# Projection of an attention layer: moments, inverse roots and loads spread over the quads, memsets on GpSimd, narrow sums in pairs

## The chip, the cores and the metric

The kernel runs on one core of a Trainium2 chip. The metric is the device time of one execution in microseconds (us). TensorE (PE) multiplies matrices, VectorE (DVE), ScalarE (ACT) and GpSimd (POOL) work element by element, and SyncE (SP) issues the DMAs.

## The reference

x is 8 x 1024 x 256 (8192 tokens), with 16 heads of 16 features and a feed-forward of 704.

```
mu, var = mean and variance of x over its 256 features
xn = (x - mu) / sqrt(var + 1e-6) * ln_g + ln_b
q, k, v = xn @ w_qkv.T + b_qkv                       # 16 heads x 16
p = softmax(where(causal, q @ k.T / 4, -inf) / 0.1)
p = p * clip(sigmoid(xn @ w_ent.T + b_ent), 0.1, 2)   # one gate per key token
x = layernorm(x + (p @ v @ w_out.T + b_out) * 0.1)
# feed-forward; both operands of each product first quantised to FP4 in blocks of 16
h = silu(fp4(x) @ fp4(w_gate).T) * (fp4(x) @ fp4(w_up).T)
x = layernorm(x + fp4(h) @ fp4(w_down).T)
```

## The kernel before, in words

Three stages follow each other: `project`, `attention`, `feed_forward`. Each engine has its own instruction list, written out in order; semaphores tie the lists together. All DMAs are issued by SP, in the order of its list; an issue that must wait holds all behind it.

**Projection.** The tokens are 16 quads of 512 tokens (`NQ`), each of four tiles of 128 (`TT`). x stays in `attn`. For each quad n:

- VectorE makes the `moments` (four `bn_stats`), `aggregate`s them to mean and variance, and `factors` makes the inverse root and its product with the mean: a chain of 12 links (`ROOT_LINKS`) on tiny tiles and one operation more, each link waiting for the one before. `STATS` says at which quad this is done for which later quads: at 0 for 2 and 3, at odd n for n + 3 and n + 4. The moments stand between the value sums, the chain at the quad's end, and the next quad's `gates` after it.
- GpSimd normalises (`norm`, L557), TensorE transposes (L635, `turn`), ScalarE scales by ln_g and ln_b into `xnT`.
- TensorE makes four qk tiles (`ft` 0 to 3, L662, eight instructions a pair of tiles, 3.60 us). ScalarE writes the leading bf16 part (L611), VectorE the rest (`rest_of`, L491), GpSimd splits the rest in two further parts (`split`, L563 and L566). The rest of tile ft waits until the split of tile ft - 2 is done, for there are two rest buffers. SP stores the parts to `qk_parts` (`store_qk`, 8 DMAs a quad). There are two sets of parts, so ScalarE waits for the stores of quad n - 2.
- TensorE makes four value tiles (L673) in two banks; each is summed with the bias by VectorE (`values`, L498) and its last column is exponentiated by ScalarE (L619), after which the bank is free: value tile t waits for the gate of tile t - 2. `gates` (L481 to L483) turns the exponentials into the gate, `gated` (L601) multiplies the values by it.

So a quad has eight slots, `ft` 0 to 3 and the value tiles 4 to 7. Beside this, part of the attention runs ahead: the "pieces", products of q and k of the first group of heads (L274), whose row maxima VectorE takes with a mask (`reduce_bank`, L302). 60 pieces of the first two groups are laid over quads 4 to 15 by `FIRST_PIECES` and `first_pieces`, after each slot's main work. In this stage they share one PSUM bank, so each waits for the reduction of the one before. They need the packed operands `qp` and `kp` (96 rows: 6 combinations of parts of 16 features), loaded from `qk_parts` by `load_packed` in 12 DMAs a group; `LOADED = 2` groups are loaded at the head of quad 2. Rows 96 to 98 of `kp` are set to 1 by a memset, and so are columns of `vg`.

x is loaded ahead: quads 0 and 1, the weights of the projection, quads 2 to 5, and at the end of quad n quad n + 5.

**Attention.** 32 groups (8 batches x 4 groups of 4 heads). A group has 12 steps: q chunk 0 with key tiles 0 to 3 (512, 384, 256 and 128 wide), q chunk 1 with key tiles 0 to 7 (five of 512, then 384, 256 and 128). Wide steps are two units, narrow ones (2, 3, 10, 11) one. Per unit TensorE makes `scores` (L880, and L883 for the mask) in one of two slots, ScalarE exponentiates (L938) into one of `RING = 4` buffers. `sums_of` (L899) multiplies by the values, fp32, four heads in four column tiles of 32, accumulating in one bank. The sum of a step stands behind the scores of the next step. Around the scores stand the 38 pieces of the next group, in `BANKS = 3` banks by `BESIDE`: one piece ahead of the unit's scores, the others behind. A piece waits for the reduction of the piece three before it. `SETS` is a list of sets of steps whose sums are issued together; here each set is one step.

VectorE reduces the pieces, GpSimd splits the maxima, TensorE turns them (L281), ScalarE copies them (L291), and SP writes them as three rows of `qp` (`load_maxima`, L264); the first scores of a group wait for these (`m_in`). In seven groups (the third of each batch but the last) VectorE and GpSimd also quantise a seventh of the feed-forward weights `wraw`.

At the head of this stage SP waits for all stores, releases the others (`left`), loads groups 2 and 3 (L231), values, and the weights of the feed-forward in five DMAs (L816 to L818), and only then begins with the groups' own DMAs: the outputs of q chunk 0 (L785), then the maxima of the next group. GpSimd sets the ones of `kp` 2 and 3 (L981) and two pads of `wraw` (L985).

## Time and profile before

| what | us |
|---|---|
| median of 3 runs | 1881.13 (1879.16 to 1881.75) |
| profiled execution | 1878.37 |
| its span, first to last instruction | 1876.5 |
| projection, attention, feed-forward end at about | 248, 1190, 1876 |

The profile is of one execution. A row of a timeline merges like instructions that follow each other; matmul ends are modelled, so the step from one matmul's start to the next one's is the safer measure of what it costs. "Granted clock" is TensorE's clock as a share of full speed. Idle time of an engine in square brackets is followed by what ended it.

### The profile page before, as it was taken

What the parts mean: (1) busy time and instruction counts of PE and PEld (TensorE: products, weight loads), DVE (VectorE), ACT (ScalarE), POOL (GpSimd) and SP (SyncE); (2) the same over time, 40 slices, a digit from 0 to 9 for tenths busy, and PEclk for the clock granted to TensorE, in tenths of its full rate; (3) what the DMA queues carried; (4) which work ended last, traced back from release to release, by engine and by line L of the source; (5) the groups of instructions that cost most, each with busy time, mean ns of one, the idle gap of its engine ahead of it and who ended that gap; (6) DMA issues with size and microseconds to landing.
All of it is one profiled execution on the core that took longest, in us unless ns stands there. A gap on an engine that the chain in (4) does not pass through costs nothing. (4 is left out here: it accounts for less than half of the span.)

```text
span 1876.5 us, 31195 instructions
## 1 busy us (share of the span) xinstructions
PE 1752.5 (93%) x10436; PEld 926.3 (49%) x10436; DVE 1490.6 (79%) x4727; ACT 953.4 (51%) x1300; POOL 615.4 (33%) x733
## 2 busy tenths in 40 slices
PE   5899989999999999999999999669999999999997
PEld 3455533334343343433434333346666666666665
DVE  6577777888888898888988885268888888888876
ACT  3445455666666666666666667423433334333331
POOL 4666630001011010110101101156465554555543
PEclk9999999999999999999999999789999999999998
DMA  5966684454545545545353541100001000010001
GB/s 148 243 187 195 161 175 74 70 89 79 93 81 81 92 76 92 86 76 95 74 91 76 86 66 35 54 32 12 23 23 45 22 22 22 22 45 22 11 12 34
DMA packets 141794, 141.76 MB, mean 76 GB/s; under 512 B 52704, under 2 KB 106080, under 8 KB 141664
## 3 DMA queue, kind: packets, MB, share of 16 engines
q1 hardware_dynamic: 141664, 140.12, 36.7%
q8 instruction: 70, 1.15, 0.3%
q14 instruction: 60, 0.49, 0.1%
HBM read 87.89 MB, written 42.99 MB: 70 GB/s over the span
## 5 line engine op out<-in xcount | busy, mean ns | idle before, releaser
L302 DVE CUSTOM_DVE_ANT_0 masked<-mx,future 128x512 bf16<-128x512 f32 (+3 forms) x1464 | 745.7, 553 | 125.3 <-PE mx L274 115.5
L938 ACT ACTIVATE pt<-st 128x1024 f32<-128x1024 f32 (+2 forms) x640 | 579.8, 941 | 329.7 <-PE st L883 260.0
L880 PE MATMUL st<-qp,kp 99*128 99x512 bf16 (+3 forms) x1536 | 397.7, 329 | 10.1 <-issue 5.1
L274 PE MATMUL mx<-kp,qp 96*128 96x512 bf16 (+3 forms) x1464 | 389.5, 330 | 14.2 <-DVE mneg L302 7.4
L899 PE MATMUL oo<-pt,vg 128*32 128x512 f32 (+3 forms) x3072 | 329.0, 500 | 0.1
L274 PEld LDWEIGHTS mx<-kp,qp 96*128 96x128 bf16 x1464 | 126.4, 97 | 311.9 <-DVE mneg L302 225.4
L883 PE MATMUL st<-identb,future 128*128 128x128 bf16 x1024 | 197.1, 221 | 0.0
L880 PEld LDWEIGHTS st<-qp,kp 99*128 99x128 bf16 x1536 | 145.2, 98 | 95.5 <-ACT pt L938 24.2
L323 POOL CAST mparts<-mneg 128x32 bf16<-128x32 f32 x32 | 6.7, 209 | 562.6 <-DVE mneg L311 554.4
L1311 PE MATMUL psum<-wdT,hT 128*128 128x256 f32 (+1 forms) x768 | 190.4, 390 | 0.0
L1288 PE MATMUL psum<-wgT,xqT 128*128 128x352 f32 x512 | 165.5, 466 | 14.2 <-DVE h L1562 6.6
L1453 POOL TENSOR_TENSOR h<-h,hi 128x704 f32<-128x704 f32 x64 | 112.6, 1759 | 169.2 <-DVE hi L1507 128.5
L1311 PEld LDWEIGHTS psum<-wdT,hT 128*128 128x128 f32 (+1 forms) x768 | 141.2, 191 | 48.1 <-issue 21.7
L1288 PE MATMUL psum<-wuT,xqT 128*128 128x352 f32 x512 | 162.4, 460 | 0.0
L302 DVE DVE_READ_ACCUMULATOR2_ANT mneg<- 128x1 f32 x1536 | 127.2, 83 | 0.0
L1461 POOL TENSOR_TENSOR hq<-h,hs 128x704 f32<-128x704 f32 x64 | 89.9, 1404 | 107.7 <-DVE h L1512 107.7
L1373 ACT ACTIVATE sg<-psum 128x704 f32<-128x704 f32 x64 | 48.4, 757 | 150.3 <-PE psum L1288 150.3
L1288 PEld LDWEIGHTS psum<-wuT,xqT 128*128 128x128 f32 x512 | 97.7, 191 | 54.6 <-issue 0.7
L1288 PEld LDWEIGHTS psum<-wgT,xqT 128*128 128x128 f32 x512 | 92.6, 191 | 61.3 <-DVE h L1562 8.7
L883 PEld LDWEIGHTS st<-identb,future 128*128 128x128 bf16 x1024 | 101.4, 99 | 39.5 <-issue 1.8
L662 PE MATMUL ps<-xnT,wqk 128*128 128x512 f32 x256 | 119.8, 606 | 1.0 <-ACT xnT L594 1.0
L899 PEld LDWEIGHTS oo<-pt,vg 128*32 128x32 f32 x3072 | 61.5, 108 | 118.8 <-issue 104.8
(122 smaller groups left out, 2041.9 us busy)
## 6 DMA issues: line engine op xcount, KB each, us to landing
qk_parts<-parts SPq DMA_DIRECT2D x128, 192.0 KB, 2.8
qp<-qk_parts SPq DMA_DIRECT2D x192, 128.0 KB, 5.4
kp<-qk_parts SPq DMA_DIRECT2D x192, 128.0 KB, 7.5
attn<-in_x SPq DMA_DIRECT2D x16, 512.0 KB, 4.9
v_gated<-vp SPq DMA_DIRECT2D x16, 512.0 KB, 2.7
vraw<-v_gated SPq DMA_DIRECT2D x32, 256.0 KB, 5.8
attn<-oT SPq DMA_DIRECT2D x256, 32.0 KB
rs<-inverse_sums SPq DMA_DIRECT2D x32, 256.0 KB
```

Of the source, the lines that this page charges most:

```text
L274: mm = pe.matmul(bank[:, at:at + w], env["qp"][g][0:ROWS, j, qt * P:(qt + 1) * P], env["kp"][g][0:ROWS, j, k0:k0 + w], start=True, stop=True)
L302: dve.tensor_tensor_reduce(out=env["masked"][:, bank_of(e), at:at + w], in0=bank[:, at:at + w], in1=mask, scale=-1.0, scalar=-MASKED, op0= ...
L662: mm = pe.matmul(qk_bank(n, ft)[:], wqk[:, k, ft * P:(ft + 1) * P], xnT[:, u, k], start=(k == 0), stop=(k == KH - 1))
L880: mm = pe.matmul(at, kp[g][0:ROWS + MROWS, j, kt * P:(kt + 1) * P], qp[g][0:ROWS + MROWS, j, q0:q0 + w], start=True, stop=not diag)
L883: mm = pe.matmul(at[:, 0:P], future[:, 2 * QUAD - P:], identb[:], start=False, stop=True)
L899: mm = pe.matmul(OO[32 * j:32 * j + 32, at:at + w], vg[:, G % VRING, kt, 32 * j:32 * j + 32], pt[:, s % RING, j, 0:w], start=(kt == 0), st ...
L938: act.activation(pt[:, s % RING, heads[0]:heads[-1] + 1, 0:w], unit(u), ACT.Exp, scale=EXP_SCALE).then_inc(exp_done, 1)
L1288: mm = pe.matmul(psum[:, bank + part, 0:HALF], xqT[:, k, t * P:(t + 1) * P], w[:, k, part * HALF:(part + 1) * HALF], start=(k == 0), stop= ...
L1311: mm = pe.matmul(psum[:, MIX + t % 2, 0:H], hT[0:rows, t % 2, k * P:(k + 1) * P], wdT[0:rows, k], start=(k == 0), stop=(k == IT - 1))
L1373: act.activation(sg[:, t % 2].rearrange("p (a c) -> p a c", a=2), psum[:, GATE:GATE + 2, 0:HALF], ACT.Silu).then_inc(silu_ready, 1)
L1453: pool.tensor_tensor(blocks(h[:, v]), blocks(h[:, v]), spread(hi[:, v], NB), ALU.mult).then_inc(hy_ready, 1)
L1461: pool.tensor_tensor(blocks(hq[:, half, t, 0:I]), blocks(h[:, v]), spread(hs[:, v], NB), ALU.mult).then_inc(hq_ready, 1)
```

## The change

It does these things, in `project` unless said otherwise:

- **Pieces**: `FIRST_PIECES` begins at quad 5 instead of 4, with 4 to 6 a quad instead of 7 and 2 by turns up to quad 11.
- **Packed loads**: `LOADED = 3`. They go out in halves of six DMAs (q or k of a group), between the stores of tiles 1 and 2 of quads 2, 3, 6, 7, 8, 9. The first values are loaded at quad 4. The weights of the feed-forward go out one DMA a quad, at quads 10 to 14. Group 3 is loaded within group 0 of the attention.
- **x**: quads 2 to 7 are loaded at the start, and quad n + 7 at the end of quad n.
- **VectorE**: moments of quads 2 and 3 are made before the loop. In the loop `beside` puts, at even quads, one `bn_stats` ahead of each slot's work (eight, for quads n + 4 and n + 5); at odd quads, the aggregates in slot 0 and one link of the chain ahead of and one behind each slot's work; quad 0 has both. The gates come after the first slot's moment or aggregates. `stats` becomes a ring.
- **GpSimd**: the memsets of `kp` and `vg` move from VectorE to GpSimd. Group 0's `kp` and `vg` ahead of `norm(0)`; those of `kp` 1 and 2, and the pads of `wraw`, between `norm(1)` and the first split.
- **Attention**: `SETS` joins adjacent steps whose widths sum to under 512: (2, 3) and (10, 11). The sum of step 1 now stands behind the scores of step 3, that of (2, 3) behind those of step 4, that of 9 behind those of 11, and (10, 11) behind those of the next group's step 0.

```
-LOADED = 2
-FIRST_PIECES = {4: 7, 5: 2, 6: 7, 7: 2, 8: 7, 9: 2, 10: 6, 11: 2, 12: 6, 13: 7, 14: 6, 15: 6}
-SETS = [(s,) for s in range(NSTEP)]
+LOADED = 3
+FIRST_PIECES = {5: 5, 6: 4, 7: 6, 8: 4, 9: 6, 10: 4, 11: 6, 12: 6, 13: 7, 14: 6, 15: 6}
+NARROW = [(s, s + 1) for s in range(NSTEP - 1) if STEPS[s][3] + STEPS[s + 1][3] < QUAD]
+SETS = sorted([(s,) for s in range(NSTEP) if not any(s in t for t in NARROW)] + NARROW)
...
-STATS = {0: (2, 3), **{n: (n + 3, n + 4) for n in range(1, NQ - 4, 2)}}
+PACKED_AT, VALUES_AT, WEIGHTS_AT = (2, 3, 6, 7, 8, 9), 4, 10
...
-                for n in range(2, 6):
+                for n in range(2, 8):
                     load(n)
...
                     if n == 2:
                         for u in range(2):
                             sp.wait_ge(qk_out[u], 16 * QK_DMAS)
-                        for k in range(LOADED):
-                            load_packed(sp, env, 0, k)
-                        for u in range(2):
-                            sp.wait_ge(v_out[u], 16)
-                        load_values(sp, env, 0)
                     for ft in range(FT):
                         store_qk(n, ft)
-                    if 0 < n + 5 < NQ and n:
-                        load(n + 5)
+                        if ft == 1 and n in PACKED_AT:
+                            load_packed_part(sp, env, 0, *divmod(PACKED_AT.index(n), 2))
+                    if n and n + 7 < NQ:
+                        load(n + 7)
+                    if n == VALUES_AT:
+                        for u in range(2):
+                            sp.wait_ge(v_out[u], 16)
+                        load_values(sp, env, 0)
+                    if WEIGHTS_AT <= n < WEIGHTS_AT + W_DMAS:
+                        load_weights(sp, env, n - WEIGHTS_AT)
...
+                def beside(n, slot, behind):
+                    if n % 2 == 0 and n + 5 < NQ and not behind:
+                        moment(n + 4 + slot // TT, slot % TT)
+                    if n % 2 and n + 4 < NQ and slot == 0 and not behind:
+                        aggregate(n + 3)
+                        aggregate(n + 4)
+                    links = range(2 * slot + behind - 1, 2 * slot + behind)
...
+                    if n == 0 or (n % 2 and n + 4 < NQ):
+                        for k in links:
+                            if k <= ROOT_LINKS:
+                                factor(batch_of(n + 3) if n else 2, k)
...
                 for n in range(NQ):
-                    if n:
-                        gates(n - 1)
                     for ft in range(FT):
                         early_maxima(n, ft)
+                        beside(n, ft, False)
+                        if n and ft == 0:
+                            gates(n - 1)
                         rest_of(n, ft)
+                        beside(n, ft, True)
...
                     for t in range(TT):
+                        beside(n, FT + t, False)
                         values(n, t)
                         early_maxima(n, FT + t)
-                        if t < len(ahead):
-                            moments(ahead[t])
-                    for m in ahead:
-                        aggregate(m)
-                    if ahead:
-                        factors(batch_of(ahead[-1]))
+                        beside(n, FT + t, True)
...
+                ones_of(0)
+                pool.wait_ge(env["ones"], 1)
+                for g in range(VRING):
+                    pool.memset(env["vg"][:, g]..., 1.0).then_inc(env["ones"], 1)
+                pool.wait_ge(env["ones"], 1 + VRING)
                 norm(0)
                 norm(1)
+                pool.wait_ge(xn_ready, TT * 2)
+                for g in range(1, LOADED):
+                    ones_of(g)
+                pool.wait_ge(env["ones"], LOADED + VRING)
+                for m in range(2):
+                    pool.memset(env["wraw"][IREST:, (m + 1) * IT * H - H:(m + 1) * IT * H], 0.0
+                                ).then_inc(env["padded"], 1)
+                pool.wait_ge(env["padded"], 2)
...
-                for g in range(LOADED, NG):
-                    load_packed(sp, env, 0, g)
                 load_values(sp, env, 1)
-                for m, w in ((0, env["w_gate"]), (1, env["w_up"])):
...
-                    if G and G - 1 + NG < NGROUP:
-                        sp.wait_ge(pv_done, NSET * G)
+                    if G - 1 + NG < NGROUP:
+                        if G:
+                            sp.wait_ge(pv_done, NSET * G)
                         load_packed(sp, env, b + (k + NG - 1) // NG, (k + NG - 1) % NG)
```

## Rows read from the trace of the kernel before

**Rows 1.** The page's first part: busy us (share of the span) and instructions of each engine.
```profile
PE 1752.5 (93%) x10436; PEld 926.3 (49%) x10436; DVE 1490.6 (79%) x4727; ACT 953.4 (51%) x1300; POOL 615.4 (33%) x733
```

**Rows 2.** Busy time by stretch, two groups of heads; granted clock, DMA share, GB/s last.
```profile
346.00:374.72 28.72, 28.64 (x227) 11.72 (x225) 24.68 (x98) 18.90 (x23) 1.67 (x6) 1.00 0.53 75
...
285.31:315.65 30.34, 30.25 (x226) 12.12 (x227) 23.61 (x92) 19.08 (x23) 1.67 (x6) 0.94 0.50 72
```

**Rows 3.** Timeline of TensorE, projection: start us, us, instruction, [idle before <-releaser].
```profile
33.82 3.60 PE L662 MATMUL ps<-xnT,wqk 128*128 128x512 f32 x8
...
61.77 3.60 PE L662 MATMUL ps<-xnT,wqk 128*128 128x512 f32 x8
...
71.87 1.14 PE L673 MATMUL ps<-wve,xnT 128*128 128x257 f32 x4 [0.45 <-ACT gate L619]
...
74.48 3.60 PE L662 MATMUL ps<-xnT,wqk 128*128 128x512 f32 x8
...
86.52 0.61 PE L274 MATMUL ps<-kp,qp 96*128 96x512 bf16 x1 [5.64 <-DVE mneg L302]
...
95.97 3.60 PE L662 MATMUL ps<-xnT,wqk 128*128 128x512 f32 x8
...
205.39 3.60 PE L662 MATMUL ps<-xnT,wqk 128*128 128x512 f32 x8
```

**Rows 4.** Timeline, SP's queue and VectorE, at quads 2 to 4.
```profile
74.33 0.62 SPq L413 DMA_DIRECT2D attn<-in_x  x1
...
79.46 1.40 DVE L462 BATCH_NORM_STATS2 stats<-attn 128x6 f32<-128x256 f32 x4 [6.31 <-DMA attn<-in_x]
```

**Rows 5.** Timeline, SP's queue and TensorE, where the second group of heads begins.
```profile
280.30 1.81 SPq L264 DMA_DIRECT2D qp<-mT  x3
...
285.31 0.59 PE L880 MATMUL st<-qp,kp 99*128 99x512 bf16 x1 [5.07 <-issue]
```

**Rows 6.** Timeline, TensorE and VectorE, narrow steps of one group of heads.
```profile
604.44 0.60 PE L274 MATMUL mx<-kp,qp 96*128 96x512 bf16 x2
...
604.97 0.85 PE L899 MATMUL oo<-pt,vg 128*32 128x384 f32 x8
...
606.09 0.08 DVE L302 DVE_READ_ACCUMULATOR2_ANT mneg<- 128x1 f32 x1
...
606.98 0.64 PE L899 MATMUL oo<-pt,vg 128*32 128x256 f32 x8
...
607.55 0.39 PE L274 MATMUL mx<-kp,qp 96*128 96x512 bf16 x1
...
609.41 0.43 PE L899 MATMUL oo<-pt,vg 128*32 128x128 f32 x8
...
609.77 0.39 PE L274 MATMUL mx<-kp,qp 96*128 96x512 bf16 x1
```

**Rows 7.** Timeline of the start: SP's queue, VectorE, GpSimd.
```profile
0.75 0.99 SPq L413 DMA_DIRECT2D attn<-in_x  x2
...
10.52 1.34 DVE L462 BATCH_NORM_STATS2 stats<-attn 128x6 f32<-128x256 f32 x4
...
19.51 2.16 POOL L557 TENSOR_SCALAR xn<-attn,rstd,nmr 128x256 f32<-128x256 f32 x4 [2.29 <-DVE nmr L474]
...
29.78 0.75 DVE L491 SCALAR_TENSOR_TENSOR rest<-ps,bqk,parts 128x512 f32<-128x512 f32 x1 [0.96 <-ACT parts L611]
```

**Rows 8.** Timeline, GpSimd and VectorE, at the gates of quad 2.
```profile
63.12 1.16 POOL L566 TENSOR_TENSOR parts<-rest,parts 128x512 bf16<-128x512 f32 x1
...
63.31 0.99 DVE L483 TENSOR_SCALAR gate<-gate 128x4 f32<-128x4 f32 x1
```

**Rows 9.** By line or tile: count, duration ns min/median/max, first and last start, forms; landing.
```profile
L981 POOL MEMSET kp<- x2: 3506/3506/3507, 250.5 to 254.0; 3x4096 bf16 x2
...
L1512 DVE SCALAR_TENSOR_TENSOR h<-hm,h x64: 891/893/1961, 1249.1 to 1852.0; 128x704 f32<-128x704 f32 x64
...
DMA to landing us min/median/max: 3.9/6.9/8.8
```

More of the change, by code:

```diff
@@ L177, in build @@
                 env[name] = sb(name, shape, dt, c)
[L178 removed]
+            for name in ("wraw_in", "padded", "ones", "v_in", "v_spread", "piece_ps", "piece_max", "mneg_ready", "split_step", "parts_ready",
                          "mT_ps", "mT_ready"):
@@ L225, in load_packed @@
 def load_packed(sp, env, b, k):
-    g = k % NG
-    for dst, parts, w in ((env["qp"][g], Q_PARTS, 0), (env["kp"][g], K_PARTS, 1)):
-        for r, part in enumerate(parts):
-            src = env["qk_d"][bass.ds(b * NG + k, 1), w, part].rearrange("o (j d) t -> (o d) j t", d=HD)
-            sp.dma_start(dst[r * HD:(r + 1) * HD], src).then_inc(env["qk_in"][g], 16)
+    for w in range(2):
+        load_packed_part(sp, env, b, k, w)
 def turned_quad(attn, quad, k):
@@ L333, in spread_values, with load_packed_part, load_weights @@
                      env["vraw"][:].rearrange("p t (j d) -> p t j d", d=HD)).then_inc(env["v_spread"], 1)
-STATS = {0: (2, 3), **{n: (n + 3, n + 4) for n in range(1, NQ - 4, 2)}}
 BATCHES = ((0, 1), (1, 2)) + tuple((n, n + 2) for n in range(2, NQ, 2))
+W_DMAS = 5
+PACKED_AT, VALUES_AT, WEIGHTS_AT = (2, 3, 6, 7, 8, 9), 4, 10
+def load_packed_part(sp, env, b, k, w):
+    g = k % NG
+    dst, parts = ((env["qp"][g], Q_PARTS), (env["kp"][g], K_PARTS))[w]
+    for r, part in enumerate(parts):
+        src = env["qk_d"][bass.ds(b * NG + k, 1), w, part].rearrange("o (j d) t -> (o d) j t", d=HD)
+        sp.dma_start(dst[r * HD:(r + 1) * HD], src).then_inc(env["qk_in"][g], 16)
+def load_weights(sp, env, i):
+    wraw, m = env["wraw"], i // 2
+    if m == 2:
+        sp.dma_start(wraw[:, 2 * IT * H:].rearrange("p (n i) -> p n i", i=I),
+                     env["w_down"].rearrange("(n p) i -> p n i", p=P)).then_inc(env["wraw_in"], 16)
+        return
+    w = env[("w_gate", "w_up")[m]]
+    v = wraw[:, m * IT * H:(m + 1) * IT * H].rearrange("p (n h) -> p n h", h=H)
+    if i % 2 == 0:
+        sp.dma_start(v[:, 0:IT - 1], w[0:(IT - 1) * P].rearrange("(n p) h -> p n h", p=P)).then_inc(env["wraw_in"], 16)
+    else:
+        sp.dma_start(v[0:IREST, IT - 1], w[(IT - 1) * P:I]).then_inc(env["wraw_in"], 16)
 def project(nc, env):
@@ L458, in _, with moment @@
             def _(dve):
+                def moment(n, t):
+                    if t == 0:
+                        dve.wait_ge(x_in[n], 16)
+                        if n >= SRING // TT:
+                            dve.wait_ge(mean_done, TT * n - SRING + TT)
+                    t += TT * n
+                    dve.bn_stats(stats[:, t % SRING, :], attn[:, t]).then_inc(stats_done, 1)
                 def moments(n):
-                    dve.wait_ge(x_in[n], 16)
-                    for t in range(TT * n, TT * (n + 1)):
-                        dve.bn_stats(stats[:, t, :], attn[:, t]).then_inc(stats_done, 1)
+                    for t in range(TT):
+                        moment(n, t)
                 def aggregate(n):
@@ new lines, in beside @@
+                def beside(n, slot, behind):
[5 more added lines that the diff above has]
+                    links = range(2 * slot + behind - 1, 2 * slot + behind)
+                    if slot == 0 and not behind:
+                        links = ()
+                    if slot == 2 * TT - 1 and behind:
+                        links = ()
+                    if n == 0 or (n % 2 and n + 4 < NQ):
+                        for k in links:
+                            if k <= ROOT_LINKS:
+                                factor(batch_of(n + 3) if n else 2, k)
@@ L982, in _ @@
                 pool.wait_ge(ones, NG + VRING)
-                for m in range(2):
-                    pool.memset(wraw[IREST:, (m + 1) * IT * H - H:(m + 1) * IT * H], 0.0).then_inc(padded, 1)
-                pool.wait_ge(padded, 2)
                 i = 0
```

66 lines of the change are left out of this document (40 added, 26 removed).

## The prediction

> **What bounds the kernel now.** I read the busy table first: TensorE is busy for 93% of the span, VectorE for 79% [rows 1]. A share over the whole span says little about a stage. The change touches the first two stages, the projection (to 248 us) and the attention (to 1190 us). The second view is the busy time by stretch, for one plain group of heads in the attention: TensorE is busy for 28.64 of 28.72 us, VectorE for 24.68 [rows 2]. TensorE bounds that stage, and VectorE has a seventh to spare on average. Third, the timeline of TensorE through the projection, read from one quad's first qk matmul to the next [rows 3]: quad 3 takes 12.7 us (61.77 to 74.48), quads 1 and 2 together 27.95, quad 4 takes 21.5. In that quad TensorE stands 5.64 us behind a reduction of VectorE. The timeline of VectorE gives the reason [rows 4]: it stands 6.31 us at the moments of quad 7, waiting for x, whose load SP issued only at 74.33, behind the 24 loads of two packed groups. Fourth, the hand-over to the second group of heads [rows 5]: SP issues the three DMAs of that group's maxima only at 280.30, behind packed loads and weights, and TensorE stands 5.07 us until 285.31. Last, one stretch of the attention around the narrow steps [rows 6].
>
> **The change, part by part.**
>
> *x and the packed loads.* x is loaded eight quads ahead instead of six, before the first packed load, and 36 packed DMAs go out in sixes over quads 2, 3 and 6 to 9. An issue costs SP under 0.5 us, so six add some 3 us to a queue whose quad lasts over 12; the stores behind them have two quads until their buffer is wanted. I count them as hidden. The wait of 6.31 us goes. Quad 4 also loses its seven pieces of the maxima (0.22 us each on TensorE, the step from one matmul to the next) and the slow clock behind the stand.
>
> *Quad length afterwards.* Quad 3 has two stands of TensorE at its value matmuls, 0.45 and 0.50 us, the first at 71.87 [rows 3]; without them a quad is 11.75 us of TensorE work. The first stand is a chain: last qk matmul, ScalarE's part, VectorE's rest, VectorE's value sum, ScalarE's gate. Whatever the change puts on VectorE inside this chain lengthens the stand. In even quads that is one moment (0.33 us, as 1.34 us for four [rows 7]): 0.45 + 0.33 = 0.8, while the second stand (two sets of four moments at once) goes. An even quad without pieces: 12.5 us.
>
> *Links between GpSimd's work.* Before, the 13 operations of an inverse root ran in one burst at a quad's end, in which GpSimd was mostly idle. Now one stands ahead of, and one behind, the work of each slot, beside GpSimd's splits and normalisations. The rows show what that can cost: a 128x4 tensor_scalar of VectorE that usually takes 0.17 us took 0.99, from 63.31 to 64.30, while GpSimd's subtraction ran from 63.12 to 64.28 [rows 8]; and in the last stage an operation with two inputs in SBUF is 0.89 us at the median and 1.96 at most [rows 9]. The Trainium skill (SBUF — State Buffer, Who interferes with whom) says that such operations of VectorE share a port pair with GpSimd and that the later one is blocked for the whole of the other's instruction; by that rule, the trace agrees, all 13 links are exposed. With no blocking at all an odd quad would be 12.4 us. With it, two links lie in the chain of the first stand while GpSimd runs normalisations of 0.55 us each: I take 1.0 us more in the stand than before, 11.75 + 1.45 = 13.2 us. The bounds are 0.1 us a link (12.4) and half a GpSimd operation for each of the six links among the values (about 14).
>
> *The sum for quads 1 to 4.* 13.2 + 12.5 + 13.2 + 12.5 = 51.4 against 95.97 - 33.82 = 62.15 [rows 3]: -10.8.
>
> *Quads 5 to 12.* Pieces: 41 instead of 34, mostly six in the odd quads, which now also carry the links. Odd: 13.2 + 1.3 for pieces + 0.1 = 14.6 (14.4 for quad 5 with five); even, four pieces: 12.5 + 0.9 + 0.1 = 13.5. Quad 12 has six pieces and neither moments nor links, 11.75 + 1.3 + the old first stand = 13.4. Sum: 14.4 + 3 x 13.5 + 3 x 14.6 + 13.4 = 112.1, against 205.39 - 95.97 = 109.4 [rows 3]: +2.7. Quads 13 to 15 hold nothing that changed.
>
> *The start.* VectorE's memsets (two of kp, two of vg) go to GpSimd. x was issued at 0.75 and the quickest load took 3.9 us, so moments can begin at 4.7, not 10.52 [rows 7, 9]: 5.8 us, less about 0.9 for three tensor_scalars that meet GpSimd's memsets. But GpSimd now sets two more kp (3.51 us each [rows 9]) and two small pads of wraw (0.3 each) behind norm(1) and ahead of the first split: 7.6 us. Norm(1) ended at 21.67 [rows 7], now about 16.8; memsets to 24.4; two splits of 1.85 (0.62, the 1.16 of [rows 8], and a gap) to 28.1, and only then may rest(0,3) run. It ran at 29.78 [rows 7] and the quad ended at 33.82, 4.0 us later. With 0.6 for links and moments the quad ends at 32.7 instead of 33.82: -1.1. Without the memsets it would be nearly 5: they eat most of the early start.
>
> *Hand-over to the second group of heads.* Two groups' loads and the weights are gone from the head of SP's queue; one group (12 DMAs, under 6 us) remains and is out at 257, long before the maxima are ready (about 268). The 5.07 us go, and with them the slow clock of the group behind: 30.34 us at a granted clock of 0.94 against 28.72 at 1.00 [rows 2]. -6.7. If the clock is not given back, -5.1.
>
> *Narrow sums in pairs.* The sums of steps 2 and 3, and of 10 and 11, are now issued together. Separate, they cost 0.57 us (256 wide: 606.98 to 607.55) and 0.36 (128 wide: 609.41 to 609.77), each with about 0.09 of idle array before it [rows 6]. By the width four rounds of columns make 0.43 and 0.21, so each block holds some 0.15 of lead. One block instead of two: 0.93 instead of 1.10 us, 0.17 saved, 62 to 64 times, 10.9 us. The Trainium skill (TensorEngine Tiling (Array Packing), Key Properties) says that changing the tiling mode drains TensorE; 10.9 us is what that rule promises here, and the rows agree with the lead.
>
> But the pair is not free. The sum of step 9 (from 604.97) used to stand between the pieces. Now the pieces of step 11 follow those of step 10 at once, and only three banks hold pieces: the sixth of this run may start when VectorE has reduced the third. VectorE works without a gap here and ends that one at 606.17 [rows 6]; its times do not move, since what feeds it does not. TensorE would come to the sixth piece at 604.66 (the third's start) + 0.22 + 0.22 + 0.47 for step 11's scores + 0.22 = 605.8 and waits to 606.22: 0.4 us, and another 0.1 at neighbours. Net at each group's end 0.49 - 0.17 = +0.32. At steps 2 and 3 VectorE is less behind: a wait of 0.09, net -0.1. All groups' rows have the same spacing, except that in the seven groups with weight quantisation VectorE already holds TensorE up just behind, which takes the delay in. 24 x 0.32 - 31 x 0.1 = +4.6. The bounds are -10.9 (no wait) and +8 (31 x 0.32 less a little).
>
> **The sum.** -1.1 - 10.8 + 2.7 - 6.7 + 4.6 = -11.3 us. Profiled execution: 1878.37 - 11.3 = 1867.1; the median of the runs lies 2.8 above it, so 1869.9.
>
> **The rivals.**
> *A, no contention and no ring wait (25%).* Links at 0.1 us hide, quads 1 to 12 gain some 5 us more, the pairs give 5 to 10.9 in place of +4.6. Speaks for it: TensorE bounds the attention. Against: VectorE's unbroken run at the narrow steps [rows 6]. Between 1854 and 1862.
> *B, the gain is eaten (10%).* Odd quads at 14.5 to 15 and the first split later still: the projection gains nothing, the hand-over gives 6.7, the pairs cost 5. About 1879, no change that can be told. It includes the case that the packed loads, though spread, hold up the stores.
> *C, slower (6%).* The ring of three banks. VectorE needs some 25 us of a group's 28.7, in lumps. If the wait is not 0.49 but over 1.1 us a group, because a late piece meets the next lump, the pairs cost more than the 20 us that decide (16 gained elsewhere and 4 of measurement): 1.3 us a group is 40 - 11 = 29, less 16: 1894.
> *D, smaller gain than forecast (9%),* -4 to -7 us: the start gains nothing and the clock does not come back. About 1875.
>
> **How the numbers follow.** The forecast has 50%: 1870, its own range 1864 to 1874. A takes the lower side; the range reaches to 1857 on that side, where its pairs give half of what they could, and to 1877 above, which takes in D. A measurement of this kernel tells about 0.2% (4 us) from no change: 1877 to 1885 is "same". Faster: the forecast, A and D, 84%. Same: most of B, 9%. Slower: 7%.
>
> **What would show it.** Quad 4 about 12.5 us and no wait of moments for a DMA; no stand between the first two groups of heads, and the second at 28.7 to 29. VectorE's small operations in the odd quads with a maximum near 1 us and a mean well over 0.17. GpSimd's memsets between norm(1) and the first split. In the attention a wait of about 0.4 us for VectorE ahead of the last piece of step 11, and groups of 28.9 to 29.0 us; groups of 28.4 would mean A, over 29.4 C. I am wrong if the links cost nothing, or if TensorE finds another way past the third bank.

## The result, and the profile after

The changed kernel takes 1850.71 us (median of four runs, 1850.16 to 1853.92) against 1880.84 for the kernel before in the same session: a ratio of 0.9848, 95% interval 0.9826 to 0.9870. It is faster by 1.5%, where 0.6% was forecast, and 6 us below the lower end of the range, 1857. The profiled execution took 1850.69 us, span 1848.9, against 1878.37 and 1876.5: 27.6 us of span to account for, by the views that were shown of the kernel before.

The page's busy table [rows 1]:
```profile
PE 1733.9 (94%) x10436; PEld 937.5 (51%) x10436; DVE 1485.2 (80%) x4723; ACT 958.7 (52%) x1300; POOL 622.9 (34%) x737
```
TensorE does the same 10436 matmuls in 18.6 us less of busy time: part of the gain is not a stand (idle time of TensorE) removed but a faster clock and the leads of narrow blocks.

Timeline of TensorE, projection [rows 3]:
```profile
31.28 3.79 PE L758 MATMUL ps<-wve,xnT 128*128 128x257 f32 x8 [4.69 <-ACT gate L704]
34.87 4.28 PE L747 MATMUL ps<-xnT,wqk 128*128 128x512 f32 x8
...
60.24 3.60 PE L747 MATMUL ps<-xnT,wqk 128*128 128x512 f32 x8
...
71.13 2.00 PE L758 MATMUL ps<-wve,xnT 128*128 128x257 f32 x8 [1.24 <-ACT gate L704]
72.97 3.59 PE L747 MATMUL ps<-xnT,wqk 128*128 128x512 f32 x8
...
85.24 3.60 PE L747 MATMUL ps<-xnT,wqk 128*128 128x512 f32 x8
...
197.74 1.45 PE L747 MATMUL ps<-xnT,wqk 128*128 128x512 f32 x3
```
Quad 0 ends at 34.87, 1.05 us later than before. Quads 1 to 4 take 85.24 - 34.87 = 50.37 us (62.15 before, 51.4 forecast): quad 3, with links, 12.73, quad 4 12.27. Quads 5 to 12 take 197.74 - 85.24 = 112.5 (109.4 before, 112.1 forecast). The granted clock is 0.50 from 29.41, within the stand of 4.69 us, to 36.24: the last value matmuls of quad 0 and the first qk matmuls of quad 1 run at half speed (3.79 and 4.28 us by the rows).

Timeline of GpSimd at the start, norm(1), the two kp memsets, the pads, the first split:
```profile
14.56 2.16 POOL L624 TENSOR_SCALAR xn<-attn,rstd,nmr 128x256 f32<-128x256 f32 x4 [2.29 <-DVE nmr L514]
16.78 6.98 POOL L637 MEMSET kp<- 3x4096 bf16 x2
23.82 0.59 POOL L653 MEMSET wraw<- 64x256 f32 x2
24.50 0.62 POOL L630 TENSOR_SCALAR parts<-rest 128x512 bf16<-128x512 f32 x1
```
The memsets end at 24.41, as forecast. VectorE's rest of tile 3 and first value sum:
```profile
28.70 0.74 DVE L562 SCALAR_TENSOR_TENSOR rest<-ps,bqk,parts 128x512 f32<-128x512 f32 x1
...
30.52 0.41 DVE L569 TENSOR_TENSOR vp<-ps,bv 128x256 f32<-128x256 f32 x1
```
The rest of tile 3 runs at 28.70, behind the second split, where 28.1 was forecast. But two links and a moment stand between it and the value sum, which begins 1.82 us after it (0.67 before, 29.78 to 30.45), and TensorE goes on at 31.28, 0.07 us later than before.

Groups of instructions of VectorE in the projection: busy us, mean ns of one, idle before. The links of the inverse root, first before:
```profile
L217 DVE TENSOR_TENSOR rw<-rstd 128x8 f32<-128x8 f32 (+1 forms) x27 | 4.5, 165 | 0.9
...
L214 DVE TENSOR_SCALAR rw<-rw 128x8 int32<-128x8 int32 (+1 forms) x9 | 1.8, 199 | 0.3
```
and after:
```profile
L524 DVE TENSOR_TENSOR rw<-rstd 128x8 f32<-128x8 f32 (+1 forms) x27 | 10.3, 380 | 0.5
L520 DVE TENSOR_SCALAR rw<-rw 128x8 int32<-128x8 int32 (+1 forms) x9 | 9.4, 1045 | 0.2
```
The means of these two rose 2.3 and 5 times; the other links rose 1.2 to 2.0 times. The 1045 ns hold one operation of 3.44 us beside a memset of GpSimd; the other eight took 0.34 to 0.96 us.

Windows [rows 2]: the second group of heads, a plain one, one that inverts sums.
```profile
270.38:299.05 28.67, 28.36 (x226) 12.09 (x225) 24.28 (x98) 19.12 (x23) 1.67 (x6) 1.00 0.50 76
329.17:357.84 28.67, 28.36 (x227) 12.10 (x225) 24.27 (x98) 19.12 (x23) 1.67 (x6) 1.00 0.44 75
357.84:387.63 29.79, 28.54 (x227) 12.10 (x225) 24.99 (x99) 19.12 (x23) 1.67 (x6) 1.00 0.52 78
```
The stand between the first two groups [rows 5] is gone, and the second runs at the full clock (1.00, 0.94 before). A plain group is 0.05 us shorter, where 0.2 to 0.3 longer was forecast.

Timeline of TensorE at the narrow steps [rows 6], from a group at the same place:
```profile
590.60 0.39 PE L272 MATMUL mx<-kp,qp 96*128 96x256 bf16 x2
591.21 0.39 PE L272 MATMUL mx<-kp,qp 96*128 96x256 bf16 x2 [0.22 <-DVE mneg L300]
591.53 0.85 PE L976 MATMUL oo<-pt,vg 128*32 128x384 f32 x8
...
594.18 0.86 PE L976 MATMUL oo<-pt,vg 128*32 128x256 f32 x16
```
The wait at the ring of three banks stands where it was forecast, ahead of step 11's last piece: 0.22 us idle by this row, 0.39 by its start against an unhindered step.

One place was not in the forecast at all: every fourth group begins a new batch, and in it VectorE takes the reciprocal of the previous batch's softmax sums, which a DMA brings. The window of one such group before:
```profile
958.90:991.67 32.77, 30.41 (x226) 12.20 (x225) 25.40 (x99) 18.91 (x23) 1.67 (x6) 0.95 0.47 71
```
and the timeline in it:
```profile
975.90 0.38 SPq L794 DMA_DIRECT2D packed_sums<-sums  x1
...
983.13 0.95 DVE L1008 RECIPROCAL packed_sums<-packed_sums 128x128 f32<-128x128 f32 x1 [2.35 <-DMA packed_sums<-sums]
```
SP issues the load at 975.90, the reciprocal starts at 983.13 after 2.35 us of waiting, and the group takes 32.77 us, at a granted clock of 0.95, in place of 28.72. Waits of VectorE for this landing (us in total, times, longest), before:
```profile
DVE packed_sums L1008 <- DMA packed_sums<-sums: 5.6, 4, 2.3
```
and after:
```profile
DVE packed_sums L1081 <- DMA packed_sums<-sums: 2.5, 3, 1.3
```
The seven groups of this kind take 210.17 us before and 203.64 after (from one group's first score matmul to the next's, added up).

Where the 27.6 us came from: projection -7.65; first two groups of heads 66.87 to 58.10, -8.8; inverting groups -6.5; 14 other plain groups -0.8; seven groups with weight quantisation 212.5 to 210.8, -1.7; the last two groups (24.25 and 23.37 to 23.63 and 22.95) -1.0; last stage -1.1; quads 13 to 15 and the way to the attention -0.2. "Projection" is here the time up to the end of quad 12. Rounding leaves a tenth or two.

### The profile page after: what moved, and what is told of

The parts are those of the page before. It is cut to its first block and busy times, and to the rows that moved or that the text cites. A ratio compares the mean times of both kernels' runs of the same rounds, so it can differ in the third digit from the quotient of the medians.

```text
span 1848.9 us, 31210 instructions
## 1 busy us (share of the span) xinstructions
PE 1733.9 (94%) x10436; PEld 937.5 (51%) x10436; DVE 1485.2 (80%) x4723; ACT 958.7 (52%) x1300; POOL 622.9 (34%) x737
## 3 DMA queue, kind: packets, MB, share of 16 engines
q8 instruction: 70, 1.15, 0.3%
## 5 line engine op out<-in xcount | busy, mean ns | idle before, releaser
L300 DVE CUSTOM_DVE_ANT_0 masked<-mx,future 128x512 bf16<-128x512 f32 (+3 forms) x1464 | 733.8, 552 | 123.5 <-PE mx L272 115.9
L272 PE MATMUL mx<-kp,qp 96*128 96x512 bf16 (+3 forms) x1464 | 381.6, 328 | 18.3 <-DVE mneg L300 12.5
L976 PE MATMUL oo<-pt,vg 128*32 128x512 f32 (+3 forms) x3072 | 314.0, 496 | 0.7 <-ACT pt L1015 0.7
L272 PEld LDWEIGHTS mx<-kp,qp 96*128 96x128 bf16 x1464 | 121.8, 97 | 314.9 <-DVE mneg L300 223.0
L1635 DVE TENSOR_TENSOR h<-sg,psum 128x704 f32<-128x704 f32 x64 | 56.8, 888 | 78.0 <-ACT sg L1446 61.8
```

What stands on the lines that cost most here:

```text
L272: mm = pe.matmul(bank[:, at:at + w], env["qp"][g][0:ROWS, j, qt * P:(qt + 1) * P], env["kp"][g][0:ROWS, j, k0:k0 + w], start=True, stop=True)
L300: dve.tensor_tensor_reduce(out=env["masked"][:, bank_of(e), at:at + w], in0=bank[:, at:at + w], in1=mask, scale=-1.0, scalar=-MASKED, op0= ...
L976: mm = pe.matmul(OO[32 * j:32 * j + 32, at:at + w], vg[:, G % VRING, kt, 32 * j:32 * j + 32], pt[:, s % RING, j, 0:w], start=(kt == 0), st ...
L1635: dve.tensor_tensor(h[:, v].rearrange("p (a c) -> p a c", a=2), sg[:, v].rearrange("p (a c) -> p a c", a=2), psum[:, UP:UP + 2, 0:HALF], A ...
```

## The experiments

Fifteen kernels ran, three or four at a time on one chip, beside shared runs of the kernel before (their median in brackets). Ratios are to those.

**The pairs, out of the changed kernel (a_single) and, by the reverse of this edit, into the one before (b_pairs).**
```diff
-NARROW = [(s, s + 1) for s in range(NSTEP - 1) if STEPS[s][3] + STEPS[s + 1][3] < QUAD]
-SETS = sorted([(s,) for s in range(NSTEP) if not any(s in t for t in NARROW)] + NARROW)
+SETS = [(s,) for s in range(NSTEP)]
```


> The changed kernel with every sum on its own again (SETS of single steps), all else as changed. What the profile of the changed kernel shows is a plain group of heads at 28.67 us with pairs against 28.72 in the kernel before. Theory 1 (waits cancel: the pair saves 0.17 us of lead twice a group, gives 0.39 us back to the third bank at the group's end, and spares some 0.15 us of waits on ScalarE): without pairs 28.72 us a group, the kernel 1 to 4 us slower than the changed one. Theory 2 (the prediction's: pairs cost 0.25 us a group): without pairs 4.6 us faster. Theory 3 (each pair saves its whole lead): 10 us slower, groups of 29.0.

> The kernel before with nothing changed but the narrow sums in pairs. Theory 1: plain groups 28.67 instead of 28.72 us, the groups with weight quantisation 30.1 instead of 30.35, the kernel 1 to 4 us faster than before. Theory 2: plain groups near 28.97, 4.6 us slower. Theory 3: 28.4, 10.9 us faster.

Without the pairs (a_single): 1858.14 us (1856.28 to 1859.19), ratio 0.9871 [0.9849, 0.9892]. The kernel before with pairs: 1874.92 (1868.99 to 1881.33), ratio 0.9964 [0.9947, 0.9981] (1880.09). The second says that pairs are worth 5.2 us (1880.09 less 1874.92). The first says 7.4 by the medians of two chips (1850.71) and 4.3 by the two ratios. By the trace a plain group goes from 28.72 to 28.67, a weight group from 30.35 to 30.12, the last two from 47.6 to 46.6: with the inverting groups' own 0.05 each some 4 us. The rest lies in the inverting groups: 208.6 in the one without pairs, 201.5 in the one with, which led to the next two.

**The reciprocal, three slots later (a_invert18, b_invert18).**
```diff
-        INVERT_AT = 15
+        INVERT_AT = 18
```


> The changed kernel with VectorE's inversion of the sums three units later (INVERT_AT 18 instead of 15). In the two profiles the load of the packed sums landed 4.1 to 7.3 us after its issue, and VectorE waits whenever it lands over about 5 us after it; one wait of 2.35 us made its group 4.05 us longer. Theory A (landing scatter): no wait is left, all seven groups that invert are within 0.2 us of plain groups, and the changed kernel becomes about 2.5 us faster. Theory B (the waits are harmless or return elsewhere): no difference.

> The kernel before with INVERT_AT 18. Its profile has four such waits, 5.6 us, in groups 12, 20, 24 and 28, which are 8.9 us longer than plain ones together. Theory A (landing scatter, the same in both kernels on average): 4 to 9 us faster than before, and the distance to the changed kernel with the same edit is about 21 to 23 us, what the projection, the hand-over and the pairs give. Theory B (the change itself keeps the load from landing late): before gains 9 us and the changed kernel nothing. Theory C (harmless): no difference.

After: 1852.72 us (1851.83 to 1853.46), 0.9842 [0.9821, 0.9863]. Before: 1876.03 (1871.27 to 1882.85), 0.9976 [0.9962, 0.9991]. VectorE waits for no landing in either, but the work now meets another lump: in the changed kernel an inverting group takes 28.98 us and the one behind it 29.06, both over 28.67, so nothing is gained; in the kernel before the seven groups fall from 210.2 to 201.7 (28.82 each) and their followers rise by 0.4 each, -5.6 net. The wait was real, and it is worth more in the kernel before.

**The long memsets of GpSimd, in chunks of a quarter, one behind the splits of each of quads 1 to 8 (a_memset_chunks).**
```diff
-                for g in range(1, LOADED):
-                    ones_of(g)
...
+                    if 0 < n <= 2 * GH:
+                        g, j = divmod(n - 1, GH)
+                        pool.memset(env["kp"][g + 1][ROWS:ROWS + MROWS, j], 1.0).then_inc(env["ones"], 1)
```


> The changed kernel, with the two long kp memsets of GpSimd (3.51 us each, between the normalisation of quad 1 and the first split) cut into eight of a quarter's size, one behind the splits of each of quads 1 to 8. Theory of the prediction (the memsets eat the early start): quad 0's end comes down from 34.87 us by 5 to 6 us, less what eight operations of 0.9 us on GpSimd cost quads 1 to 8 (up to 0.3 us each): 2.5 to 5.5 us faster than the changed kernel, about 1846 us. Rival (TensorE's 4.69 us stand in quad 0 has another cause, the split chain itself or VectorE's links): quad 0 keeps its end within 1 us and the time stays at 1850.

1846.08 us (1844.85 to 1848.54), 0.9824 [0.9798, 0.9849] (1879.68). TensorE's timeline in quad 0:
```profile
27.24 1.14 PE L761 MATMUL ps<-wve,xnT 128*128 128x257 f32 x4 [1.29 <-ACT gate L707]
28.89 1.14 PE L761 MATMUL ps<-wve,xnT 128*128 128x257 f32 x4 [0.52 <-ACT gate L707]
```
The stand of 4.69 us is one of 1.29, and quad 0 takes 15.26 us in place of 20.26. The projection ends at 231.53 in place of 236.38: the two memsets cost 5 us here, where the forecast had them eat some 4 (nearly 5 less 1.1). The clock is granted in full from 17.90 to 92.99, so the gain is of two kinds: 2.9 us less of stand, and the half clock that no longer follows it (quad 1, too, takes 12.43 in place of 13.12). Against the kernel before, quad 0 ends 3.95 us earlier (29.87).

**One piece moved out of the wait at the ring (a_piece_moved); quad 15 gets one piece fewer with it.**
```diff
-BESIDE = [2, 1, 2, 1, 3, 2, 1, 1, 2, 1, 2, 2, 2, 2, 2, 2, 2, 2, 3, 3]
+BESIDE = [3, 1, 2, 1, 3, 2, 1, 1, 2, 1, 2, 2, 2, 2, 2, 2, 2, 2, 3, 2]
```


> The changed kernel, with one piece of the maxima moved from the last unit of a group (three pieces beside it, then two) to unit 0 of the next (two, then three). Theory (the ring of three banks makes TensorE wait 0.39 us at the last piece of step 11, since the pair lets step 11's pieces follow step 10's at once): the wait goes or moves behind the group's first step; if it goes, a plain group takes 28.3 to 28.4 us in place of 28.67 and the kernel is 8 to 12 us faster, about 1840. Rival (VectorE's lump of reductions only meets the next piece a step later): the wait reappears at unit 0, a plain group stays within 0.05 us of 28.67 and the time at 1850.

1847.21 us (1844.96 to 1852.55), 0.9830 [0.9803, 0.9857]. Window of a plain group:
```profile
329.00:357.56 28.56, 28.36 (x227) 12.07 (x225) 24.27 (x98) 19.22 (x23) 1.67 (x6) 1.00 0.45 76
```
Neither theory's number: 0.11 us shorter, where 0.3 to 0.4 or nothing was expected. TensorE's waits for VectorE's maxima fall from 12.5 us (47 of them) to 7.2 (17), so the wait of the ring was real and cheap to avoid, but a group gained only 0.11 of its 0.39 us. What takes the rest was not followed up. The reciprocal comes 0.5 us later in a group here (22.46 against 21.95), yet the landings of this execution were late enough to give inverting groups of up to 32.78.

**Parts of the change done alone in the kernel before.** In b_weights_late the five weight loads leave the head of SP's queue in the attention and stand behind the first maxima's loads:
```diff
                     if G + 1 < NGROUP:
                         load_maxima(sp, env, G + 1)
+                    if G == 0:
+                        for m, w in ((0, env["w_gate"]), (1, env["w_up"])):
...
```
In b_x_ahead SP loads x eight quads ahead:
```diff
-                for n in range(2, 6):
+                for n in range(2, 8):
...
-                    if 0 < n + 5 < NQ and n:
-                        load(n + 5)
+                    if n and n + 7 < NQ:
+                        load(n + 7)
```


> The kernel before, with the weight loads alone moved from the head of SP's queue in the attention to behind the first maxima's loads. Theory of the prediction (the second group of heads waits 5.07 us for its maxima because SP is busy with packed loads and weights): if the weights are most of it, the maxima's loads leave up to 8 us earlier, the stand of 5.07 us shrinks to 0 to 2 us, the two first groups of heads come down from 66.9 us to 59 to 62, and the kernel is 5 to 8 us faster: about 1874. Rival (the packed loads, or another thing, hold the queue): the stand stays above 4 us and the time at 1880.

> The kernel before, with x alone loaded eight quads ahead in place of six, and nothing else changed. Theory (quad 4's 21.5 to 27.9 us is VectorE's wait for x, whose load is issued behind 24 packed loads): quad 4 comes down to 13 to 16 us, the projection ends 6 to 12 us earlier, and the kernel is that much faster: 1868 to 1874. Rival (quad 4 waits for something else that the packed loads delay, the stores of qk above all): quad 4 or 5 stays at 20 us or more and the time at 1880.

Weights late: 1871.79 us (1866.19 to 1876.93), 0.9955 [0.9936, 0.9973]. Windows of the first two groups, and TensorE's timeline:
```profile
251.41:284.97 33.56, 31.52 (x219) 12.26 (x217) 24.40 (x94) 18.74 (x22) 9.26 (x10) 0.90 1.03 167
284.97:313.69 28.72, 28.63 (x226) 11.73 (x225) 24.68 (x98) 18.91 (x23) 1.68 (x6) 1.00 0.56 98
```
and
```profile
267.41 0.38 PE L274 MATMUL mx<-kp,qp 96*128 96x512 bf16 x1 [1.96 <-DMA kp<-qk_parts]
```
The stand of 5.07 us at the second group is gone (62.28 for the two in place of 66.87), and a smaller one appears: 1.96 us for a packed load that lands late while the DMA engines are full (share 1.03). In the changed kernel, where the packed loads are early too, it isn't there.

x ahead: 1870.44 us (1865.32 to 1882.02), 0.9963 [0.9942, 0.9984]. Quad 4 takes 14.23 us (21.49, or 27.9 in the profile of b_pairs), with its seven pieces and no stand over 0.6. With x early, the packed loads in their old place leave no long stand in quad 4.

**The load of the sums, issued ahead of the scatter:** in the changed kernel (a_sums_early), in the same with one-by-one sums (a_sums_single), in the kernel before (b_sums_early).
```diff
+                    if b and k == 0:
+                        load_sums(b - 1)
                     scatter(G, 0)
-                    if b and k == 0:
-                        load_sums(b - 1)
```


> The changed kernel, with SP's load of the previous batch's sums (the one whose landing VectorE's reciprocal waits for in the seven groups that invert sums) issued ahead of the scatter of that group's first half in place of behind it. Theory (these groups' excess over a plain group is the wait for a landing that comes 3.3 to 8 us after an issue at 16 to 17 us of the group, while the reciprocal wants it at 21.95 us, and nothing else): the load leaves some microseconds earlier, the waits go in all seven, the seven groups take 200.7 us in all (203.64 in the profile of the changed kernel), a plain group stays at 28.67, and the runs of this kernel lie closer together: about 1847 to 1848 us against 1850.7. Rival (the load waits on SP for the landing of the last scatter, and leaves no earlier, or it delays the scatter behind it): waits of VectorE for the sums stay at 2 us or more, or a new wait stands in their place, and the time stays at 1850.

> The same kernel with the early load of the sums, and the narrow sums one by one again. With the waits for the landings out of both, the difference between the two kernels is the price of the pairs alone. The prediction on record (pairs cost 4.6 us: a wait of 0.49 us at the bank ring less 0.17 of lead saved, in 24 groups): this one is 4.6 us faster than its sister. The theory now (the pairs save what the ring wait takes and a little more: 0.05 us in a plain group, 0.24 in a group with weight quantisation, some 1 us in the last two): this one is 3 to 4 us slower, and its seven inverting groups take 201.0 us. Rival (pairs also shorten the landing itself, so that the earlier difference of 7 us between the two was not scatter): this one is 6 to 8 us slower.

> The kernel before, with SP's load of the sums ahead of the scatter of the inverting group's first half, and nothing else changed. Theory (in the kernel before, too, the seven inverting groups' excess of 9.1 us over plain ones is the late landing of the sums, which has nothing to do with the change): the seven take 201 to 202 us in place of 210.2 and the kernel is 5 to 8 us faster than before. Rival (what held the landing up in the kernel before was something that the change removed): the load, issued earlier, still lands late, and the waits stay above 3 us in all.

a_sums_early: 1848.46 us (1847.88 to 1850.0), 0.9843 [0.9817, 0.9869]; a_sums_single: 1853.42 (1852.44 to 1855.15), 0.9872 [0.9848, 0.9895] (1876.69). Waits of VectorE for the sums in the first:
```profile
DVE packed_sums L1081 <- DMA packed_sums<-sums: 0.7, 2, 0.4
```
The load leaves SP at 12.9 to 13.9 us of the group in place of 16 to 17.4, but takes 5.5 to 9.5 us to land in place of 2.5 to 8. It now follows the twelve packed loads directly; that this is the reason is not shown. Most of the wait goes, not all, and the seven groups take 201.59 us. With this wait out of both, one-by-one sums cost 5.0 us by the medians and 3.4 by the groups of the two traces. That is the price of the pairs: a gain of 3.4 to 5, where the forecast had a loss of 4.6. b_sums_early: 1875.23 (1873.94 to 1879.88), 0.9991 [0.9979, 1.0002] (1877.59). Its seven groups take 201.73 us as expected, but its time falls by 2 us, which its interval doesn't tell from nothing, and not by 5 to 8: a miss. Its first group of heads took 38.10 us and its quad 4 24.41 (36.53 and 21.49 in the profile of before), so other scatter of this kernel may hide the gain; how much of it cannot be read from one trace.

**Either kernel once more.**

> The kernel before once more, for a second profile of it. If the late landings of the sums are scatter alone, its seven inverting groups lie anywhere between 201 and 211 us. If one-by-one sums make them systematically later than paired ones, as four profiles of either kind so far suggest (207.8 to 211.0 against 201.5 to 205.9), they take 207 us or more again. Quad 4, 21.5 to 27.9 us so far, again over 20.

> The changed kernel once more, for a second profile of it. If the difference is systematic, its seven inverting groups take under 206 us again; if it is scatter, they can take 208 to 210 as well. Quad 0 at 20.3 us, the first two groups of heads at 58 to 59.5 us and a plain group at 28.67 in either case: these are no scatter.

1877.23 us (1874.61 to 1886.97) and 1850.12 (1847.99 to 1852.86), the latter 0.9856 [0.9835, 0.9878]. The inverting groups take 209.1 and 202.7 us. Over all profiles with the load in its old place and the reciprocal at 15, five with one-by-one sums have 207.75 to 210.95 (mean 209.3), and six with pairs 201.54 to 205.89 (mean 203.8): the ranges do not meet. The reciprocal comes 0.15 us later in a group with pairs (21.95 against 21.80), and the mean landing is 5.16 us after the issue (42 landings, deviation 1.35) against 5.78 (35, 1.17). The first is by construction; why the landings should be quicker stays open, and the difference is only two standard errors.

**The links in a burst again, but for quad 0 (a_burst).**
```diff
+                    if n:
+                        links = range(ROOT_LINKS + 1) if slot == 2 * TT - 1 and behind else ()
```


> The changed kernel, with the 13 links of each inverse root of quads 1 to 11 in one burst behind the last slot of the odd quad, as they were before, and the moments still spread. Theory of the prediction (links among GpSimd's work are blocked by it, and two of them in the chain of TensorE's first stand cost an odd quad 1.0 us): the first stand of an odd quad shrinks by up to 1 us; the burst of 13 at 0.17 us lies at the quad's end, where it holds up the last reductions by up to 2 us. Odd quads 12.2 to 13.2 us without pieces if the burst hides, 0 to 5 us gained over six odd quads. Rival (the burst is what the change was right to take away: it delays the next quad's rest and value sums): odd or even quads grow by 0.5 to 2 us each and the kernel is 3 to 10 us slower.

1851.36 us (1849.92 to 1851.84), 0.9856 [0.9826, 0.9886]. Quads 1 to 4 take 54.3 us in place of 50.4, quads 5 to 12 109.1 in place of 112.5: +3.9 and -3.4. Odd quads with pieces are 1.5 to 1.7 us shorter (quad 7: 12.95 against 14.48), the even ones 0.4 to 2.0 us longer; quad 2's first stand shows where it goes:
```profile
59.55 2.68 PE L760 MATMUL ps<-wve,xnT 128*128 128x257 f32 x8 [2.12 <-ACT gate L706]
62.02 4.65 PE L749 MATMUL ps<-xnT,wqk 128*128 128x512 f32 x8
```
A part of the second row is clock: it is 0.50 from 60.73 to 64.14 behind the stand, and again from 88.03 to 91.45. So both theories were half right: the spread links cost an odd quad with pieces 1.5 to 1.7 us, more than the forecast's 1.0, and the burst costs the quads behind as much in all. Spreading the roots, by itself, is worth nothing here; what gained in quads 1 to 4 was x.

**The three mends together.** a_best has the chunks, the moved piece and the early load of the sums.

> The changed kernel with three edits together: the kp memsets in eight chunks behind the splits of quads 1 to 8, one piece moved from the last unit of a group to unit 0 of the next, and the load of the sums issued ahead of the scatter. Theory (the three act in different places, and add up): quad 0 at 15.3 us in place of 20.26, a plain group at 28.56 in place of 28.67, no waits for the sums' landing: 4.8 + 2.4 to 3.3 + 3 us below the changed kernel, about 1839 us. Rival (the reciprocal, which wants its data 0.5 us later in a group when the piece is moved, or the earlier load, brings a new wait of VectorE): an inverting group stays over 28.8 and the time above 1843.

1840.68 us (1840.12 to 1841.79), 0.9804 [0.9778, 0.9829] (1876.69). A plain group takes 28.56 us in it, the inverting groups 200.36 in all, quad 0 15.64. It beats both kernels, the changed one by some 10 us (1850.71 and 1850.12, on other chips).

## Why the prediction was wrong

The direction was right, and most of the mechanisms stood where they were put. Of the 16.3 us by which the change of the profiled span, -27.6, went past the -11.3 of the sum, 14.6 lie in two places: 8.1 in the pairs (+4.6 forecast, -3.5 by these two profiles) and 6.5 in the inverting groups.

- **Narrow sums in pairs: the step that failed.** Forecast +4.6, measured -3.4 to -5.0 (a_sums_single against a_sums_early). Its mechanism is there: the wait ahead of step 11's last piece, and the saving at steps 2 and 3 (5.34 to 5.22 us, -0.12, -0.1 forecast). "Net at each group's end 0.49 - 0.17 = +0.32" is what was mis-sized. The wait is 0.39 us. The pair of blocks takes 0.46 + 0.33 = 0.79 us, where two took 0.57 + 0.36, and one gap of 0.09 goes: 0.23 saved. The prediction's own lead of 0.15 gives that too (0.43 + 0.21 + 0.15 = 0.79); its "0.93 instead of 1.10" kept both leads. The stretch around step 11, from the piece ahead of step 10's scores to the piece behind the pair's sum, grew from 6.23 to 6.45, +0.22. And some 0.15 us of small waits for ScalarE's exponentials, which the sum did not look at, vanished between the sums of steps 3 and 4 (1.79 to 1.63 us from the piece behind the one to the other): -0.05 a group in all, where 0.32 - 0.1 was forecast. The weight groups, for whose end "VectorE already holds TensorE up" was an argument and not a row, gained 0.23 us each where 0.1 was forecast, 1.7 in all; the last two groups, where few or no pieces are left to wait for the ring, gained 1.0.
- **The inverting groups: a term that was missing.** -6.5 us of the profiled span. "All groups' rows have the same spacing" was read from plain groups. The windows of groups 4, 8, ... 28 show 28.7 to 32.8 us, 9.1 us in all above seven plain groups. That this term would shrink was no part of the sum; here the forecast missed for want of it, and part of the 6.5 is luck of the landings. In the profiles it goes with the pairs: the two of the kernel before have 210.2 and 209.1, the two of the changed one 203.6 and 202.7, b_pairs 201.5, a_single 208.6. The medians of the runs don't confirm that: the pairs give 5.2 us (b_pairs) and 4.3 to 7.4 (a_single) with these waits in, and 5.0 with them out. Whether pairs shorten the waits stays open.
- **Hand-over.** Forecast -6.7, measured -8.8. The stand of 5.07 us and the 1.6 of slow clock behind it went as said. The other 2 us lie in the first group. Windows of its first microseconds, before:
```profile
248.78:251.78 3.00, 3.00 (x12) 1.32 (x11) 1.97 (x6) 1.02 (x1) 1.27 (x1) 0.50 0.36 138
251.78:254.78 3.00, 3.00 (x16) 1.61 (x14) 1.81 (x13) 1.83 (x2) 3.00 (x2) 0.52 0.98 175
```
and after:
```profile
240.95:243.95 3.00, 3.00 (x12) 1.38 (x12) 2.01 (x6) 1.02 (x1) 1.09 (x1) 0.51 0.39 158
243.95:246.95 3.00, 3.00 (x25) 1.30 (x23) 2.24 (x12) 2.54 (x3) 2.41 (x1) 0.92 0.96 180
```
  Both kernels stand 3.86 us between projection and attention, and both come back at half clock (1.2 GHz); before it lasts 3.00 + 2.88 us, after 2.94 + 0.48. That gives back 1.2 us. It is not fixed by the change: in the profiles of a_sums_early and a_invert18 this stretch of half clock lasts 6.83 us again, and the first two groups take 59.4 in place of 58.1. Why it differs, and the remaining 0.9, stay open.
- **Quads 1 to 4.** Forecast -10.8, measured -11.8. The wait for x was the cause of quad 4's stand: b_x_ahead gives 7.3 us, and its seven pieces another 2.0. Quads 1 and 2 gave the rest. "13.2 + 12.5" were 13.12 and 12.26 for the first pair, of which 0.7 is half clock and not links, 12.73 and 12.26 for the second.
- **Quads 5 to 12.** Forecast +2.7, measured +3.1. The price of links among GpSimd's work is confirmed by their mean (165 to 380 ns) and by a_burst; "an odd quad 14.6" was 14.5 to 14.9, but quad 5, 14.4 in the forecast, took 15.67; the even ones, at 13.1 to 13.4 for 13.5, made up for it.
- **Start.** Forecast -1.1, measured +1.05. "Two splits to 28.1" held within 0.6 us. What was mis-sized is "0.6 for links and moments": rest and value sum came 0.6 and another 1.15 us late. And the half clock that came with the stand of 4.69 us, 1.0 us up to the quad's end, was not in the sum. Links met the memsets too (a shift of 8 columns took 3.44 us, 0.48 with the memsets in chunks). Against the profile of before_again the same start would be a gain of 0.4: there quad 0 ends at 35.30, since the full clock is granted from 25.53 and not from 22.55. "Without the memsets it would be nearly 5" was 3.95 (a_memset_chunks).
- **Last stage.** -1.1 us, not in the sum; the same stage scatters between 685.8 and 688.5 us over these profiles, and the 688.5 is the profile of before, so no effect is shown.

Of the rivals, A came nearest (25%, 1854 to 1862), though for the wrong reason: contention and the ring wait are both there. The Trainium skill (SBUF — State Buffer, Who interferes with whom) says that of VectorE and GpSimd the one that issues first holds the shared ports for its whole instruction, and the other is blocked. The traces agree: the mean of a link rose from 165 to 380 ns, and the shift of 3.44 us ended at 23.79, with the memset beside it (23.76). The Trainium skill's rule on draining at a change of tiling mode (TensorEngine Tiling (Array Packing), Key Properties) promised 10.9 us by the forecast's working; the pairs gave 3.4 to 5.0, as the ring took part of it back. No run here separates a drain from the lead of any new block.

The forecast's time was also set against runs that scatter. The kernel before has medians of 1876.7 to 1880.8 in five sets of runs and single runs from 1871.6 to 1887.0, and its quad 4 takes 21.5 to 27.9 us with the landing of x; the changed kernel's runs lie between 1848.0 and 1853.9. The profile of before was a quick one at its start: quads 0 and 1 took 29.5 us in it and 32.7 in before_again, where the clock is granted later and falls to half once more (42.59 to 46.01). The second profiles of the two kernels differ by 33.3 us of span (1879.7 and 1846.4), the first by 27.6. A part of what a change like this gains is the loss of such a dependence, and one profile cannot show its mean.

## What to carry to other kernels

Before a sum is made from one repeated group, list the length of every repetition: those that differ name the waits that the typical one doesn't show, and here they held a quarter of the gain between the two profiles, part of it scatter. Price a merge of short blocks at every kind of repetition, the last ones too, and count the small waits that it removes as well as the one that it makes. Small chained operations of VectorE cost what GpSimd runs beside them, and a long memset there is best cut up and put behind the work that somebody waits for.

## What the runs showed of the hardware that was not expected

A wait of VectorE for a landing can cost TensorE twice its length. In the inverting groups waits of 1.03, 1.38 and 1.65 us made a group 1.12, 1.47 and 1.74 us longer at a granted clock of 1.00; waits of 1.91, 2.00, 2.35 and 3.19 us made it 3.50, 3.70, 4.05 and 6.20 longer, with the clock at 0.95 for the first three and 0.90 for the last. The length alone does not decide it: in a_burst a wait of 2.02 us made its group 2.11 longer at a clock of 1.00. TensorE stood 1.94 us at one go there, 1.83 and 1.92 in the groups with the waits of 1.91 and 2.00, which lost the clock. What decides stays open.

The small load of 64 KB that they wait for took 2.5 to 8.0 us from issue to landing at the same place of these kernels (77 landings), and 5.5 to 9.5 in a_sums_early, where it was issued 3 us earlier, directly behind twelve loads of 128 KB.
